# Two-layer cross-attention and expert kernel: the second batch's stacked q made by TensorE instead of by transfers

**Profile.** How to read it: one execution, slowest core, us unless ns; L and a number is a source line. 1 busy time by engine, 2 the same in 40 slices (tenths; PEclk the granted TensorE clock), 3 DMA queues, 4 the chain that set the end, 5 groups by cost and what they waited for, 6 DMA issues and landing times. The chain is left out here.

```text
span 422.7 us, 6768 instructions
## 1 busy us (share of the span) xinstructions
PE 327.6 (77%) x2074; PEld 242.3 (57%) x2074; DVE 247.3 (59%) x840; ACT 158.0 (37%) x376; POOL 150.1 (36%) x172
## 2 busy tenths in 40 slices
PE   2697999899867745579779999978775739799860
PEld 1345455555457745568554666634674639698860
DVE  2779668785576831466566677673654613346532
ACT  2524354545324511232134544443342214445440
POOL 3302212120821435310621021566166654635560
PEclk9889899999989985897799999998888758989995
DMA  7302582200656649764401330027574568879914
GB/s 250 130 1 50 151 248 54 49 2 2 194 152 154 190 130 278 198 163 105 126 25 45 74 83 6 21 82 230 130 217 130 181 166 236 276 219 342 368 65 149
DMA packets 48707, 59.92 MB, mean 142 GB/s; under 512 B 7677, under 2 KB 32003, under 8 KB 48672
## 3 DMA queue, kind: packets, MB, share of 16 engines
q1 hardware_dynamic: 41136, 51.19, 41.7%
q0 software_dynamic: 3520, 6.34, 4.6%
q10 hardware_dynamic: 4016, 1.97, 1.6%
HBM read 40.66 MB, written 12.37 MB: 125 GB/s over the span
## 5 line engine op out<-in xcount | busy, mean ns | idle before, releaser
L1017 PE MATMUL ps_s<-xT,fw 128*128 128x128 f32 x488 | 79.7, 309 | 11.3 <-DVE xT L1372 5.9
L706 ACT ACTIVATE probs<-ps_s 103x512 f32<-103x512 f32 (+1 forms) x96 | 56.1, 596 | 64.6 <-PE ps_s L926 54.0
L1017 PEld LDWEIGHTS ps_s<-xT,fw 128*128 128x128 f32 x488 | 71.3, 221 | 14.2 <-DVE xT L1372 7.6
L1202 DVE TENSOR_REDUCE negm<-ps_a 128x4 f32<-128x308 f32 x128 | 53.9, 470 | 25.1 <-PE ps_a L906 23.2
L607 POOL DMA_INDIRECT routed<-pay,slot x48 | 47.7, 995 | 58.1 <-DVE slot L1327 23.2
L624 POOL DMA_INDIRECT expert_out<-xt x46 | 45.3, 984 | 37.0 <-ACT xt L771 26.3
L1362 DVE SCALAR_TENSOR_TENSOR qr<-qr,ps_s 128x256 f32<-128x256 f32 x46 | 19.3, 419 | 51.5 <-ACT qr L761 30.6
L925 PE MATMUL ps_s<-qs,ks 128*103 128x512 f32 (+1 forms) x96 | 46.4, 484 | 2.5 <-issue 1.7
L906 PE MATMUL ps_a<-ks,qs 128*128 128x308 f32 x128 | 38.0, 329 | 2.2 <-DMA qs<-qhl 1.6
L926 PE MATMUL ps_s<-augT,aug 128*103 128x512 f32 (+1 forms) x96 | 39.2, 409 | 0.0
L581 POOL TENSOR_SCALAR ve<-mv 128x4 f32<-128x4 f32 x16 | 4.2, 263 | 97.0 <-DVE mv L1152 96.9
(11 more groups left out here) (180 smaller groups left out, 545.4 us busy)
## 6 DMA issues: line engine op xcount, KB each, us to landing
fw<-f_in SPq DMA_DIRECT2D x46, 384.0 KB
fw<-f_in SPq DMA_DIRECT2D x30, 321.0 KB
qs<-qhl SPq DMA_DIRECT2D x112, 64.0 KB, 2.0
xt<-routed SPq DMA_DIRECT2D x46, 65.0 KB
routed<-xt ACTq DMA_DIRECT2D x2, 960.0 KB, 5.0
xt<-routed SPq DMA_DIRECT2D x30, 64.0 KB
routed<-xt SPq DMA_DIRECT2D x30, 64.0 KB
routed<-pad SPq DMA_DIRECT2D x18, 65.0 KB
```

The lines of the kernel that those rows point to most:

```text
L706: nc.scalar.activation(probs[0:KSIZE[j], s, :], ps_s[(NS * n + s) % SCORE_BANKS][0:KSIZE[j], :], ACT.Exp, scale=SCALE).then_inc(exp_ok, 1)
L1017: last = nc.tensor.matmul(up_bank[j % 2][:, c * P:(c + 1) * P], weights_of(j)[:, c * P:(c + 1) * P], xT[j % 2][:, :], start=True, stop=True)
L1202: nc.vector.tensor_reduce(negm[:, i, g * HPG:(g + 1) * HPG], a[:, 0:GK].rearrange("p (h k) -> p h k", h=HPG), AX.X, ALU.max, negate=True). ...
```

**Timings so far.**

| what | before |
|---|---|
| median of 3 runs | 423.69 us (417.52 to 426.12) |
| profiled execution, its own time | 424.52 us |
| profiled execution, span | 422.7 us |
| mean granted TensorE clock | 0.897 |
| TensorE matmul busy | 327.6 us (77%) |
| VectorE busy | 247.3 us (59%) |
| ScalarE busy | 158.0 us (37%) |
| GpSimd busy | 150.1 us (36%) |
| transfers qs<-qhl from SyncE | 112, 64.0 KB each, 2.0 us to landing |

**Reference program.**

```python
x = x + tanh(g_xattn[0]) * L0_xattn(layernorm(x), ctx, Wq, Wkv, Wo, bo)            # rotary q and k
x = x + tanh(g_ffn[0])   * L0_ffn(layernorm(x), Wr, br, W1, b1, W2, b2)            # top 1 of 8, relu
x = x + tanh(g_xattn[1]) * L1_xattn(layernorm(x), ctx, ctx, mask, Wq, bq, ...)     # masked
x = x + tanh(g_ffn[1])   * L1_ffn(layernorm(x), w_gate, w_gate_proj, w_up_proj, w_down_proj)  # top 2 of 8
# attention: softmax(q @ k.T * hd ** -0.5) @ v, then @ Wo + bo
```

**Change tried.** The low-half stage of the second batch issues no transfers any more (`if n > 1`). In their place TensorE multiplies the split q with the selection matrices: groups 0 and 1 in step 1, groups 2 and 3 in step 2, in the two PSUM banks ps_n and ps_d, and ScalarE copies each group to qs[1] in the same steps. The second batch's maxima begin in step 2 with two units a step over eight steps, where they began in step 3 with two or three a step over seven. `by_dma`, which counts the transfers into a buffer of qs, leaves n = 1 out, and the wait of the high half starts with n = 4. Select matrices and qhl are as before.

```diff
@@ -108,10 +108,10 @@
 ]
 UNITS = [1, 2, 2, 2, 1, 2, 2, 2, 1, 1]
 UNITS_ALONE = [2] * 8
-UNITS_SECOND = [2, 2, 2, 3, 2, 3, 2]
+UNITS_SECOND = [2, 2, 2, 2, 2, 2, 2, 2]
 OPENING = {
     0: {"stats": -26, "normalise": -25, "turn": -22, "project": -20, "high": -19, "low": -18, "spread": -17},
-    1: {"stats": -20, "normalise": -17, "turn": -15, "project": -2, "high": -1, "low": 0, "maxima": 3},
+    1: {"stats": -20, "normalise": -17, "turn": -15, "project": -2, "high": -1, "low": 0, "spread": 1, "maxima": 2},
 }
 K_COPIES, Q_COPIES = (6, 4), (1, 0)
 TILE_AT = [51, 70, SECOND + 51, SECOND + 77]
@@ -376,7 +376,7 @@
 
         def by_dma(n):
 
-            return len(range(n % 3 or 3, n + 1, 3))
+            return len([m for m in range(n % 3, n + 1, 3) if m > 1])
 
         opening_bank = [ps_s[0], ps_s[1], ps_n, ps_d]
 
@@ -550,7 +550,7 @@
                         if k == TILE_AT[p] + max(FIRST_ROWS[p], t - ROWS_AHEAD):
                             load_rows(p, t)
                 for n in due("low", k):
-                    if n:
+                    if n > 1:
                         spread_q(n)
                     if n == 1:
                         sp.dma_start(w[1][:, :], w_in[1]).then_inc(ld_w[1], 16)
@@ -681,7 +681,7 @@
 
             def high_q(n):
                 act.wait_ge(q_ok, n + 1)
-                if n >= 3:
+                if n >= 4:
                     for g in range(GROUPS):
                         act.wait_ge(qspread[(n - 2) % 3][g], 64 * by_dma(n - 2))
                 nc.scalar.activation(qhl[0][n % 2][:, :], qr1[:, :], ACT.Copy).then_inc(qh_ok, 1)
@@ -691,6 +691,12 @@
                 for g in range(GROUPS):
                     act.wait_ge(q_turn, g + 1)
                     nc.scalar.activation(qs[0][:, g, :], opening_bank[g][:, :], ACT.Copy).then_inc(q_taken, 1)
+
+            def take_pair(i):
+
+                for g in range(2 * i, 2 * i + 2):
+                    act.wait_ge(q_turn, GROUPS + g + 1)
+                    nc.scalar.activation(qs[1][:, g, :], opening_bank[2 + g % 2][:, :], ACT.Copy).then_inc(q_taken, 1)
 
             def copy_augT(n):
                 act.wait_ge(augt_tr, n + 1)
@@ -791,8 +797,11 @@
                 if k == AUG_AT:
                     act.wait_ge(ld_aug, 16)
                     nc.scalar.activation(aug[:, :, :].rearrange("p g k -> p (g k)"), augf, ACT.Copy).then_inc(s_aug, 1)
-                for n in due("spread", k):
+                if k == at_step(0, "spread"):
                     take_q()
+                for i in range(GROUPS // 2):
+                    if k == at_step(1, "spread") + i:
+                        take_pair(i)
                 for n in due("augment", k):
                     copy_augT(n)
                 for n in due("sums", k):
@@ -858,6 +867,16 @@
                         last = nc.tensor.matmul(opening_bank[g][:, :], copies(Q_COPIES, c, g), qhl[c][0][:, :], start=c == 0, stop=c == 1)
                     last.then_inc(q_turn, 1)
 
+            def spread_pair(i):
+
+                pe.wait_ge(qh_ok, 2)
+                pe.wait_ge(ql_ok, 2)
+                for g in range(2 * i, 2 * i + 2):
+                    pe.wait_ge(q_taken, GROUPS + g - 1)
+                    for c in range(2):
+                        last = nc.tensor.matmul(opening_bank[2 + g % 2][:, :], copies(Q_COPIES, c, g), qhl[c][1][:, :], start=c == 0, stop=c == 1)
+                    last.then_inc(q_turn, 1)
+
             def values(l, j):
 
                 if l == 0 and j == 0:
@@ -894,8 +913,8 @@
                 g, i = divmod(u, TPB)
                 if u == 0 and b == 0:
                     pe.wait_ge(ks_ok, 2 * (l + 1))
-                if i == 0 and n == 0:
-                    pe.wait_ge(q_taken, g + 1)
+                if i == 0 and n < 2:
+                    pe.wait_ge(q_taken, GROUPS * n + g + 1)
                 elif i == 0:
                     pe.wait_ge(qspread[n % 3][g], 64 * by_dma(n))
                 bank = ring()
@@ -1037,13 +1056,16 @@
                     project(n)
                 for n in due("output", k):
                     output(n)
+                if k == at_step(0, "spread"):
+                    spread_q()
+                for i in range(GROUPS // 2):
+                    if k == at_step(1, "spread") + i:
+                        spread_pair(i)
                 for l in range(LAYERS):
                     if k == KEYS_AT[l]:
                         keys(l)
                     if k == KEYS_SPREAD_AT[l]:
                         spread_keys(l)
-                    for n in due("spread", k) if l == 0 else ():
-                        spread_q()
                     for j in range(KT):
                         if k == VALUES_AT[l][j]:
                             values(l, j)
```

**Estimate beforehand.** TensorE's in-order queue was taken as the bound; +2.8 (new wait) + 2.0 (matmuls) - 1.6 (old wait) - 0.3 (earlier maxima) = +2.9 us, cut to 2.5, gave 423.7 + 2.5 = 426.2 us, between 421 and 432.

**After the run.** Change in run time: +1.0%.

| what | before | changed |
|---|---|---|
| median of 26 runs each | 424.53 us | 426.63 us |
| lowest and highest | 417.52, 428.46 us | 423.0, 433.6 us |
| ratio to before, 95% interval | | 1.0104 [1.0067, 1.0141] |
| profiled execution, its own time | 424.52 us | 426.03 us |
| profiled execution, span | 422.7 us | 423.9 us |

The changed kernel is slower by about 0.5 to 1%. The two medians lie 2.1 us apart, the ratio stands for 0.0104 x 424.5 = 4.4 us. The ratio thus leans to the larger difference, and the size is known only to be between some 2 and 6 us.

What follows compares the result with a forecast made beforehand.

Steps and rivals of the forecast that it cites:

- In-order TensorE, nothing made up later: TensorE's program-order queue releases the chain of attention, routing, experts; a microsecond lost near 35 us cannot be made up.
- The new wait: First pair in step 1, ahead of the last value matmuls, waits for VectorE's low half of q: +2.8 us.
- The matmuls: Four added pairs of 512-column matmuls on TensorE, 0.5 us a pair at full clock: +2.0 us.
- ScalarE's four copies: The copies lie beside, on an engine with room, busy 3.52 of 8.00 us.
- The old wait: TensorE's wait for the sixteen transfers, before the first two maxima units, until 40.26 us, goes away: -1.6 us.
- The early start of two units: Two maxima units of the second batch done a step sooner, so later steps are shorter: -0.3 us.
- The clock: New 2.8 us idling drops TensorE to 1.2 GHz: some 6 us more, 433 us; slower by over 2%: 0.13.
- the sum of +2.9 us: New wait +2.8, matmuls +2.0, old wait -1.6, earlier maxima units -0.3; a little may be absorbed, leaving +2.5 us.

**Why the prediction was right in its outcome, and what it missed.**

The main cause: TensorE works through its queue in order and has no slack here, and the change put a pair of matmuls into it 2.5 us before their input was there. With that wait taken away and the eight matmuls kept (they read the first batch's halves, which were long ready), the kernel took 421.43 us against 422.91 us for the kernel before on the same chip (ratio 1.0006 [0.9966, 1.0045]), where the changed kernel, in runs of its own, stands at 1.0104 [1.0067, 1.0141]; the stretch from the second score tile to the end of the second batch's maxima fell from 21.10 to 17.98 us. The lower clock behind the wait is part of that fall, with about 1.4 us. The eight added matmuls are the second part: doubled, they added 1.85 us to the stretch, to 22.95 us. The saved wait for the transfers, 1.57 us, did not pay for both. All lengths of this stretch are from one trace each.

Point by point:

- **In-order TensorE, nothing made up later.** It was foreseen that a microsecond lost near 35 us would be carried on. It was: the first expert plan (the table that sends rows to experts) starts 52.8 us behind the end of these maxima in the kernel before, in the changed one and in four further variants. Behind that plan the traces no longer bear it out: from there to the end they take 316.8 us before, 316.5 us changed, and 315.0 to 319.9 us in the variants. The Trainium skill, "PSUM — Partial Sum Buffer", section "Engine vs sequencer instructions", says that matmuls start and complete in program order. The traces agree, as the value matmuls, with their inputs ready, start 3.0 us later in the changed kernel (37.82 against 34.84 us), behind the waiting pair.
- **The new wait, foreseen at 2.8 us.** The low half of q is written by VectorE. The wait measured 2.53 us and ended 0.10 us behind VectorE's instruction, so the mechanism is the one foreseen.
- **The matmuls, foreseen at 2.0 us.** They took 1.86 us at full clock, and another eight of the same made the stretch 1.85 us longer. ScalarE's four copies, foreseen to lie beside, hold up nothing on TensorE in the trace.
- **The old wait, 1.6 us saved.** The wait is gone from the trace. The Trainium skill, "DMA: Bandwidth & Descriptors", section "Anatomy of one DMA — SWDGE (gpsimd) path", gives a transfer that GpSimd issues a fixed cost of about 2.0 us. These were issued by SyncE, and the profile shows a like size for them, a median of 2.0 us to landing at 64 KB.
- **The early start of two units, foreseen to save 0.3 us.** With the old start the stretch was 0.68 us longer, in one trace each.
- **The clock: this step failed.** The prediction took the fall to 1.2 GHz behind the new idling for an extra, unlikely loss of some 6 us and left the clock out of the sum. In fact it fell about a microsecond behind the end of the wait, though the engine then had no gap: the granted clock was 0.67 from 37.0 to 40.2 us, and 0.50, the level of 1.2 GHz, from 38.2 to 41.0 us, at a price of about 1.4 us (5.14 us for work that took 3.74 us at full clock), not 6 us. What hid the error is that the kernel before paid a like toll already: behind its wait for the transfers the granted clock was 0.71 from 40.2 to 44.2 us, and the third batch's projection took 3.56 us, against 1.96 us in the changed kernel, which reaches it at full clock, 1.6 us saved. Both terms were missing from the sum, and they nearly cancel. The Trainium skill, "TensorE: Matmul & The Clock Gate", Part 1, has the gate at half rate after idling and at full rate after sustained work. These two waits agree, and the two kernels without a long wait, the one that did not wait for q and the one with the pairs a step later, ran at full clock (1.00 from 37.0 to 44.2 us). A fall without such a wait is on record too: in the kernel before the clock was 0.57 from 28 to 32 us, behind six microseconds in which TensorE was busy for 5.50 us, mostly with maxima matmuls at VectorE's pace.

So the sum of +2.9 us, cut to +2.5 us, stands beside +2.25 us in the stretch and +2.1 us between the medians, for a reason that was partly luck. The terms as measured give 2.53 (new wait) + 1.86 (matmuls) + 1.4 (clock behind it) - 1.57 (old wait) - 1.6 (clock behind that) = +2.6 us; the rest to +2.25 us is about what the early start had been taken to save. The ratio, which leans high, says +4.4 us, at least 2.8 us. Where a remainder beyond the stretch's 2.25 us would lie is open: in single traces, the time from the first plan to the end differs from kernel to kernel by up to 4.9 us (315.0 to 319.9 us), and no run was made to tell it apart.

The strongest counter-experiment is one of order. With all pairs one step later, behind the transposes of their steps (and the maxima at their old start), TensorE met the low half ready, no wait for it was left, the clock stayed at 1.00, and the stretch took 17.00 us, against 18.85 us in the kernel before; the whole kernel stood at 0.997 [0.9909, 1.0032]. The idea of the change, transfers replaced by matmuls, thus was not at fault in the stretch: the place in the queue was. That the whole kernel gains by it is not shown. The early start of the maxima is not what cost: with the old start alone put back the stretch took 21.78 us, against 21.10 us in the changed kernel.

**What to carry to other kernels.**

Before work is put into an in-order queue that is over 90% busy, look up the time at which its last input is ready and place it behind everything that is ready earlier; here the place in the queue decided between +2.25 and -1.85 us in the stretch. Where the trace shows the clock fall behind a wait of TensorE, count that wait twice, once for itself and once for the work that then runs at the lower clock, and do so for the waits that a change removes as well as for those that it adds. On an engine that is nearly always busy and ends the waits of the others, added work costs its whole duration (eight more matmuls lengthened the stretch by 1.85 us, where 2.0 us had been estimated for them).

**What the runs showed of the hardware.**

Idle gaps of 1.57 us (before) and 2.53 us (changed) in TensorE's work were followed by a mean granted clock of 0.71 and 0.67 over the next 3 to 4 us, though the engine was then busy 3.87 of 4.00 and 3.20 of 3.20 us. Gaps of 0.78 to 0.99 us in the two kernels without the long wait left it at 1.00. The length of a gap is not the whole matter, as these rows of the kernel before show, taken while sixteen maxima matmuls ran at VectorE's pace (13 of them in 5.03 us, with 0.30 us idle ahead of them), and behind them:

```profile
22.00:28.00 6.00, 5.50 (x20) 2.95 (x18) 5.46 (x15) 2.16 (x4) 0.00 (x0) 1.00 0.00 0
28.00:32.00 4.00, 3.93 (x9) 1.67 (x9) 2.15 (x8) 0.00 (x0) 0.00 (x0) 0.57 0.01 2
```

What lowered the clock there was not tested. The same 512-column float32 projection took 3.56 us at the lower clock and 1.94 to 1.96 us at the full one. Also, a wait on a semaphore of VectorE was shown as "issue" before the waiting matmul; its true cause had to be found from the end of VectorE's instruction, 0.10 us earlier.
